# Order of transposes and spread of loads in a gated delta-style attention layer with a structured FFN, 8 cores

**Profiler page.** One profiled execution on the slowest core, in us unless ns is written; L12 is line 12 of the kernel. 1 busy time (PEld: TensorE's weight loads), 2 busy tenths in 40 slices (PEclk: granted clock), 3 DMA queues, 4 the chain that ended last, 5 costly groups with the idle time before them and its releaser, 6 DMA issues.

```text
span 741.4 us, 16726 instructions; the slowest of 8 cores (720.9 to 741.4 us)
## 1 busy us (share of the span) xinstructions
PE 660.6 (89%) x4586; PEld 299.4 (40%) x4586; DVE 410.5 (55%) x877; ACT 363.6 (49%) x571; POOL 127.4 (17%) x216
## 2 busy tenths in 40 slices
PE   1799799899799897689988999999999999998987
PEld 1344334344344343244434444444444444443432
DVE  5277247156146255035557664666876457576774
ACT  2456166355255255156554776246356634636420
POOL 2211001001001002012533330232132121122100
PEclk9999999999899899889999999999999999999999
DMA  8999976966966959989999759247574842534404
GB/s 189 250 148 198 269 161 167 211 157 165 194 152 176 196 147 177 171 172 168 186 215 194 193 119 249 64 109 165 120 185 132 239 88 68 130 88 128 159 1 143
DMA packets 155891, 119.37 MB, mean 161 GB/s; under 512 B 118028, under 2 KB 119326, under 8 KB 155792
## 3 DMA queue, kind: packets, MB, share of 16 engines
q1 hardware_dynamic: 142256, 93.23, 54.2%
q0 software_dynamic: 13536, 24.97, 18.5%
HBM read 87.51 MB, written 15.32 MB: 139 GB/s over the span
## 4 chain that ended last, share of the span: by engine, by line
PE 58%; issue 10%; ACT 9%; SPq 8%; DMA 8%; DVE 6%; DVEq 1%; ACTq 0%
PE pRG L415 26%; PE pRG L429 12%; PE pRG L615 6%; PE pRG L567 5%; DMA s_vt<-s_v 3%; SPq L1953 3%; SPq L1932 3%; DMA s_kt<-s_k 3%; ACT L902 2%; PE pO L515 2%; DMA s_lnxT<-s_ln 1%; ACT L1001 1%; PE pG L441 1%; PE pA L478 1%; ACT s_v L902 1%
## 5 line engine op out<-in xcount | busy, mean ns | idle before, releaser
L415 PE MATMUL pRG<-s_lnxT,s_w 128*128 128x512 bf16 x1408 | 342.4, 388 | 2.3 <-ACT s_v L902 1.8
L415 PEld LDWEIGHTS pRG<-s_lnxT,s_w 128*128 128x128 bf16 x1408 | 130.6, 99 | 154.5 <-issue 15.2
L429 PE MATMUL pRG<-s_pre,s_diag 128*128 128x512 bf16 x608 | 159.4, 384 | 10.0 <-DVE s_pre L1253 5.8
L1253 DVE CAST s_pre<-pRG 128x512 bf16<-128x512 f32 x76 | 52.7, 693 | 134.8 <-PE pRG L415 134.0
L880 ACT CAST s_pre<-pRG 128x512 bf16<-128x512 f32 x76 | 44.5, 585 | 91.0 <-PE pRG L415 91.0
L429 PEld LDWEIGHTS pRG<-s_pre,s_diag 128*128 128x128 bf16 x608 | 56.6, 99 | 77.4 <-issue 19.9
L902 ACT ACTIVATE s_v<-pRG 128x512 bf16<-128x512 f32 x64 | 37.8, 597 | 73.4 <-DMA s_vt<-s_v 38.9
L1361 DVE TENSOR_TENSOR s_kt<-s_kt,s_ekT 128x512 bf16<-128x512 bf16 x64 | 42.1, 687 | 52.0 <-DMA s_kt<-s_k 51.4
L1771 POOL TENSOR_SCALAR_AFFINE_SELECT s_dsb<-s_dsb 128x1024 bf16<-128x1024 bf16 x24 | 29.2, 1215 | 154.1 <-ACT s_dsb L975 154.1
L890 ACT ACTIVATE s_k<-pRG 128x512 bf16<-128x512 f32 x64 | 38.2, 597 | 33.5 <-PE pRG L429 31.9
L615 PE MATMUL pRG<-s_wbig,s_ln2T 128*128 128x512 bf16 x192 | 45.9, 390 | 0.0
(11 more groups left out here) (172 smaller groups left out, 754.6 us busy)
## 6 DMA issues: line engine op xcount, KB each, us to landing
s_w<-wscr SPq DMA_DIRECT2D x144, 256.0 KB, 3.3
s_x<-x SPq DMA_DIRECT2D x16, 512.0 KB, 5.2
s_w<-wcat POOLq DMA_DIRECT2D x32, 256.0 KB, 7.2
wscr<-s_w SPq DMA_DIRECT2D x32, 256.0 KB, 6.3
s_xa<-x SPq DMA_DIRECT2D x10, 512.0 KB, 5.7
s_xa<-x POOLq DMA_DIRECT2D x10, 512.0 KB, 5.7
s_x<-x POOLq DMA_DIRECT2D x8, 512.0 KB, 6.7
y<-s_x SPq DMA_DIRECT2D x8, 512.0 KB, 3.0
```

The source lines that it names most:

```text
L415: ins = pe.matmul(ps, wr[i % NW][:, chunk(dc)], lnxT[u % 2][:, dc, :], start=(dc == 0), stop=(dc == 7))
L429: ins = pe.matmul(ps, dg[:, cc, chunk(tap)], pre[:, i % NB, tap:tap + 512], start=(tap == 0), stop=(tap == 3))
L1253: dve.tensor_copy(out=pre[:, i % NB, 3:515], in_=pR[p.bank[(u, cc)]]).then_inc(sem("v_pre"), 1)
```

**Old kernel.**

- time, median of 3 runs (lowest to highest): 746.43 us (745.57 to 751.14)
- the profiled execution: own time, span of its slowest core (5): 743.0 us, 741.4 us
- spans of odd cores (five state tiles, three own tiles): 740.6, 739.1, 741.4, 737.7 us
- spans of even cores (five own tiles): 722.0, 726.1, 724.6, 720.9 us
- mean granted TensorE clock, odd cores / even cores: 0.972 to 0.979 / 0.992 to 0.996
- busy on core 5: TensorE, VectorE, ScalarE, GpSimd: 660.6, 410.5, 363.6, 127.4 us

**Reference program.**

```python
x = x + attn(layernorm(x))        # 16 heads of 64
x = x + ffn(layernorm(x))         # complex 512 x 512 matrix, built from two small factors

def attn(x):
    mixed = silu(causal_conv(x @ W_qkv.T, taps=4))       # q, k, v
    q, k, v = split(mixed);  z = x @ W_z.T
    beta = sigmoid(x @ W_b.T);  g = -exp(A_log) * softplus(x @ W_a.T + dt_bias)
    q = l2norm(q) / 8;  k = l2norm(k)
    # per head, row after row:
    S = S * exp(g_t) + outer(k_t, v_t * b_t);  o_t = q_t @ S
    return (rmsnorm(o) * silu(z)) @ W_out.T
```

**Patch.** In state tiles the transposes of x's first two row blocks are issued after the second v weight block's reload, and v's transposes 0 and 1 after the third's; before, v and x alternated. Each load of x by GpSimd also waits for a projection of the tile, and the eight loads of output weights, all in the last state tile before, are put two by two into the last four state tiles. At the start the first weight block's load moves from ahead of the wait for x's third row block to behind it.

```diff
--- before.py
+++ after.py
@@ -1792,10 +1792,12 @@
             if j == 7:
                 const("c_bias", biasb, d_bias.broadcast_to([128, 1024]))
 
-        def x_load(m):
+        def x_load(m, u, cc):
+
 
             if m >= 4 * NT:
                 return
+            pool.wait_ge(sem("pe_proj"), p.wpos[(u, cc)] + 1)
             pool.wait_ge(sem("v_norm"), p.xprev(m)[-1] + 1)
             pool.dma_start(out=xhomes[p.xhome(m)], in_=xrow(m)).then_inc(sem(p.xsem(m)[0]), 16)
 
@@ -1856,10 +1858,10 @@
             if not p.own(u):
                 for i in range(8):
                     w_load(u, V_ + i)
-                    if u == NPRE - 1:
-                        wout_load(u, V_ + i, i)
+                    if u >= NPRE - 4 and i in (2, 6):
+                        wout_load(u, V_ + i, 2 * (u - NPRE + 4) + i // 4)
                     if i % 2 == 1:
-                        x_load(p.xnext(4 * u + 4 + i // 2))
+                        x_load(p.xnext(4 * u + 4 + i // 2), u, V_ + i)
                 continue
             for k in range(4):
                 a, b = 2 * k, 2 * k + 1
@@ -2009,11 +2011,16 @@
             if not p.own(u):
                 for i in range(8):
                     weights(u, V_ + i)
-                    if i >= 1:
+                    if i == 1:
+                        x_turn(m, False)
+                        x_turn(m + 1, False)
+                    if i == 2:
+                        v_turn(u, 0)
+                    if i >= 2:
                         v_turn(u, i - 1)
                     if i >= 4:
                         k_turn(u, i)
-                    if 1 <= i < 5:
+                    if i in (3, 4):
                         x_turn(m + i - 1, False)
                 continue
             k_turn(u, 0)
@@ -2072,7 +2079,6 @@
         nc.sync.dma_start(out=xhomes[m], in_=xrow(m)).then_inc(sem(f"x{m}"), 16)
     nc.gpsimd.dma_start(out=i128b, in_=d_i128).then_inc(sem("c_i128b"), 16)
     nc.gpsimd.dma_start(out=wab.rearrange("p a b -> p (a b)"), in_=d_wab).then_inc(sem("c_wab"), 16)
-    nc.gpsimd.dma_start(out=wr[0], in_=d_w[K_]).then_inc(sem("wload32_0"), 16)
     nc.sync.dma_start(out=i128f, in_=d_i128).then_inc(sem("c_i128f"), 16)
     nc.sync.dma_start(out=cw.rearrange("p a b -> p (a b)"), in_=d_cw).then_inc(sem("c_cw"), 16)
     nc.sync.dma_start(out=prow[:, 0:2], in_=d_prow).then_inc(sem("c_prow"), 16)
@@ -2089,7 +2095,7 @@
     vector_first()
     scalar_first()
     nc.gpsimd.wait_ge(sem("x2"), 16)
-    for i in range(1, NW):
+    for i in range(NW):
         nc.gpsimd.dma_start(out=wr[i], in_=d_w[K_ + i]).then_inc(sem(f"wload32_{i}"), 16)
 
     with nc.If(half < 1):
```

**After the run.** The kernel now needs 2.4% more time.

| | before | after |
|---|---|---|
| time, median (lowest to highest), 4 runs each | 746.47 us (745.57 to 751.14) | 766.11 us (763.07 to 771.26) |
| ratio, 95% interval | | 1.0236 [1.0198, 1.0273] |
| spans of odd cores, profiled execution | 740.6, 739.1, 741.4, 737.7 us | 761.5, 752.4, 758.5, 761.1 us |
| spans of even cores | 722.0, 726.1, 724.6, 720.9 us | 723.7, 728.2, 720.9, 723.4 us |
| granted TensorE clock, odd cores | 0.972 to 0.979 | 0.955 to 0.968 |

What follows compares the result with a forecast made beforehand. Odd cores bound the kernel, TensorE limiting their five state tiles except for transpose waits. Removing 13 us of waits and 6 to 7 of clock loss gave 19, of which 12 were kept: 734 us, range 724 to 745.

Steps and rivals of the forecast that it cites:

- x's first two transposes start once normalised, some 4 to 6 us ahead: In state tiles, x's earlier start lets v's transpose 1 go out 1 to 2 us earlier, with no x before it.
- half of the 26.4 us of waits for v and x: TensorE's waits for DMA transposes in five state tiles, 20.7 us for v and 5.7 for x; 13 us removed.
- the clock that was to come back: Half of the clock loss after stalls, about 2.7 us at each of five, regained on odd cores: 6 to 7 us.
- what was hoped of it: Odd cores to gain 19 us in all from shorter waits and regained clock, of which 12 were kept.
- the way to 750 us: Strongest opposite case: v's transpose 0 4 us late in five tiles, first weights 2 us later, nothing saved; slower 0.07.
- The spread of x's loads and of the output weights: x's loads and the output weights, all eight in the last state tile before, spread out; no size given.
- most of the waits in the last state tile: Most of TensorE's waits for v and x placed in the last such tile, 6.5 and 5.3 us.
- The stall costs clock as described: Eight matmuls after a stall take 3.58 us against 1.90 usually, about 1.7 us more, and near 1 us in the convolution.
- nothing was to be counted for the late first weight block: At the start, where even cores see only the changed start, no gain or loss was counted.

**Why the prediction was wrong.**

It forecast 734 us (724 to 745) and gave 0.07 to slower; 766.11 us was measured, a ratio of 1.0236.

- **The main cause.** In state tiles x's first transposes now start at the same moment as x's loads, and v's transposes, queued behind them, come too late for TensorE. The same normalisation releases both: it produces the block to be transposed, and it frees the home that the next load overwrites. With the order changed alone the kernel took 781.28 us (ratio 1.0483); with the same order and x's loads cut to a sixteenth it took 727.63 us (0.9709). TensorE's wait for v on core 1 was 66.0 us in the first and 10.9 us in the second; on the other odd cores it was 39.5 to 48.9 us and 8.6 to 16.1 us.
- **The step that failed: "x's first two transposes start once normalised, some 4 to 6 us ahead", so that v's transpose 1 goes out 1 to 2 us earlier and half of the 26.4 us of waits for v and x goes away.** x's first transpose did go out earlier, by 5.8 us in the third state tile of core 5, counted from the same matmul of TensorE. But v's transpose 1 went out 3.1 us later, not earlier: issuing v's transpose 0 held SyncE's queue for 6.35 us (1.18 before), and that transpose landed after 15.0 us, where it had taken 3.9. The step kept the landing times of the old place, where the two loads of x that the same normalisation releases had been asked for from 174 us on, 4 us ahead of the first transpose of v. The wait for v, which was to fall, rose from 20.7 to 49.4 us on core 5; with it the clock that was to come back was lost, the granted clock of the odd cores going from 0.972 to 0.979 down to 0.955 to 0.968.
- **The order by itself.** With x's loads out of the way the new order is worth what was hoped of it and more: 740.97 us with the old order and the small loads, 727.63 us with the new, odd cores at 715 to 720 us against 730 to 737. So the order was worth having, and the loads released beside it were left out of the sum.
- **The new wait was named and priced too low.** The prediction said that v's first transpose "now has two x's ahead of it and may become the new wait", and put it at 4 us in each of five tiles as the way to 750 us. It is that wait, but of 9.9 us a tile on core 5 (49.4 over 5), and the two x's ahead are not what makes it: with small loads they stand ahead as well, and the wait on core 1 is 10.9 us in two pieces over all five tiles.
- **The spread of x's loads and of the output weights was named as a help, with no number of its own.** With the old order, holding x's loads back alone gave 758.69 us (1.018); what makes that cost is not shown. With the new order it helped, 766 us with it and 777.42 us without (1.0415). There it kept two of the four loads of a tile away from the first transposes: in the third state tile of core 5, with the whole change, they went out at 190.0, 195.5, 213.6 and 219.5 us, with v's first transpose asked for at 194.2 and landed at about 209. The whole change is thus the order's loss, partly mended by the held loads. The spread of the output weights, together with the late first weight block, changed nothing clear of the noise in either of the two pairs of runs that differ in them alone; the spread by itself was not measured.
- **A reading.** The prediction put most of the waits in the last state tile; its rows give 6.5 and 5.3 us there, 11.8 of 26.4, less than half.
- **What was right.** The waits of the gates for x's transposes, 5.7 us, are gone. The stall costs clock as described: after the wait of 11.15 us on core 5 eight matmuls take 3.12 us for 1.89, at a granted clock of 0.59 on average from 209.5 to 213.0 us, so mostly at the lower level of 1.2 GHz (0.50), and 1.00 from there to 220 us. The even cores did not move (720.9 to 728.2 us, before 720.9 to 726.1), so nothing was to be counted for the late first weight block.

The Trainium skill, "DMA: Bandwidth & Descriptors", section "Issuing engines are not separate DMA queues", says that transfers started by SyncE and by GpSimd run on the same 16 DMA engines and interleave. The trace agrees: with the order changed alone, core 1, from 194 to 199 us, packets of GpSimd's queue took 67% and packets of SyncE's queue 59% of the time of the 16 engines. Loads and transposes asked for 0.4 us apart landed about twice as late there as on the same core before (medians 9.3 us for 4.6, 12.2 us for 5.1).

**What to carry to other kernels.**

Before moving a transfer earlier, ask what else the same event releases, and look at which stretch of the DMA engines it moves into: a landing time belongs to the place where it was measured. Where a transfer that the bottleneck engine waits for gets late like this, try the bulk loads that nobody needs for a whole tile in a stretch where no such transfer is in flight. When one edit costs in one order and gains in another, cut the bytes of the suspected neighbour and run both orders again: here this told an overlap from a queue in two runs.

**What the runs showed of the hardware.**

Transposes and loads in flight together moved far fewer bytes in some stretches, and not in all. With the order alone, core 1, third state tile, while both are in flight (last columns: granted clock, share of the DMA engines, which sums packet times and may pass 1, and GB/s):

```profile
194.00:199.00 5.00, 5.00 (x27) 2.44 (x26) 3.82 (x9) 3.80 (x6) 0.15 (x1) 1.00 1.26 134
```

On core 5 of the same execution, in the same tile, the packets come in turns: x's first transpose in the first of these stretches, the loads in the second, x's second and v's transposes in the third, as the loads end:

```profile
199.00:200.00 1.00, 1.00 (x6) 0.47 (x5) 0.11 (x2) 0.88 (x2) 0.00 (x0) 1.00 1.24 251
200.00:203.00 3.00, 3.00 (x18) 1.55 (x16) 2.47 (x7) 2.06 (x4) 0.00 (x0) 1.00 0.86 259
203.00:206.00 3.00, 3.00 (x15) 1.18 (x13) 2.00 (x5) 1.03 (x2) 1.06 (x2) 1.00 1.15 297
```

Mixed, the engines moved 134 GB/s at a full share; one kind after the other, 251 to 297 GB/s. On core 5 the loads landed in 6.0 and 6.4 us, x's first two transposes in 6.4 us and v's in 6.6 us (medians of 192 to 212 us), and TensorE did not wait for v's first transpose. The Trainium skill, "Advanced Engine Details and Errata", section "X-Bar Transpose (TRN2)", holds that transposing DMAs are as fast as regular ones. The stretches in turn agree: the one of transposes alone moved 251 GB/s, the one of loads 259 GB/s; the mixed one moved half of either. Why one tile falls into turns and another mixes was not settled.
